# A macaron block on eight cores: LayerNorm in halves, input blocks contiguous in HBM, a shorter cosine, one cut moved to GpSimd, and a new order of steps

## The chip, the cores and the metric

The kernel runs on the 8 cores of one Trainium2 chip. The metric is the device time of the slowest core in microseconds (us); the number given for a kernel is the median of its runs. The cores don't talk to each other: each gets its own copy of the inputs, with its own 128 rows first, and writes its own 128 rows of the output.

## The reference, cut to what matters

The input x has 1024 rows of 256. Three residual sub-blocks follow one another, each with a LayerNorm ahead of it:

```python
x = x + 0.5 * ffn(layernorm(x), w_router, w_gate, w_up, w_down)
x = x + attention(layernorm(x), basis_*, phase_*, amp_*)
x = x + 0.5 * ffn(layernorm(x), w_router, w_gate, w_up, w_down)
# ffn: top 2 of 8 experts by softmax of their scores, silu(gate) * up of 96 each, down
# attention: 16 heads of 16; every projection is (x @ basis.T) @ (amp * cos(phase)).T
# layernorm: (x - mean) / sqrt(var + 1e-5)
```

## The kernel before, in words

**Work and tiles.** Rows are 8 tiles of 128, in two blocks of four tiles (512 columns once transposed). A core computes the first ffn and the keys and values for all 8 tiles, since its queries need them, and everything after that only for its own tile 0. Exactness comes from splitting each float32 operand into a high part (a cast to the matmul's 32-bit format) and a low part (the operand minus the high part); a product is three products of parts. So each weight block has a SPLIT step: ScalarE copies the high part (L521), GpSimd subtracts the low part (L464).

**The order.** The list `stages` (L64 to L107) gives one order of steps. Each engine walks the whole list and issues its own share of each step, in that order; semaphores join the engines. An instruction that waits holds up everything behind it on its engine. The steps named later: STATS (VectorE, sums of one tile, L637), LN (VectorE finishes mean and variance, L641 to L653; GpSimd raises to the power -0.5, L458), XN (normalised x: VectorE tiles 0 and 1 of a block, L666; ScalarE tiles 2 and 3, L533), XT (TensorE transposes, L919; ScalarE takes the high part, L527; VectorE the low, L725), G and U (gate and up products, L883), WEIGH, HI, LO (routing weight by GpSimd, high part by ScalarE, low part by VectorE, L444, L509, L709), DOWN (L996), HOLO (cosine of the phases times amp, L798 to L800), KEY (a key projection, L1027, and its first cut to bfloat16 by ScalarE, L553, with the rest by VectorE, L749), KEY_REST (second cut by ScalarE, L559; third cut by VectorE, L759), MAX (a head's scores and their row maximum, L1077 and L804), PARTS (the maximum cut in two by GpSimd, L493 and L495), SCORES (scores again, transposed, L1099, and exp by ScalarE, L604), PV (L1117), WARM and WARM_X (products of the identity that nothing reads, L914; each shows as two matmuls of about 0.12 us at full clock).

**The loads.** SP issues all loads into one queue: x tiles 0 and 1 (L359), x tiles 2 and 3 (L360), the router, gate and up weights of the first third, phase, x tiles 4 to 7 (L368), the other weights. In HBM x is [128, 8 tiles, 256] float32: each of the 128 rows of a load takes 2 KB (4 KB in the last) out of a pitch of 8 KB; gate and up loads take 2 KB out of a pitch of 6 KB. The keys' cuts are copied by DMA from SBUF to SBUF into a stack that MAX reads (L394), 7 copies for each half of a block's heads, 6 of them of keys.

**The start.** For block 0, LN waits for all four tiles, then come power, XN, eight transposes, two high parts, and the first product G(0,0). It waits for the low part of the weights before its first matmul (L969). In VectorE's order the STATS of tile 4, and with it the wait for L368's load, stands ahead of block 0's low parts (L725). WARM_X stands ahead of XT on TensorE.

Of the kernel before, what the change touches and what calls it, by code (L numbers as in the profile page):

```python
# [36 lines left out]
def macaron_block(nc, x_in, w_gate, w_up, w_down, w_router, basis, basis_out, phase, amp, out):  # L37
    _, TILES, D = x_in.shape
    E = w_router.shape[2]
    CH = w_gate.shape[1]  # L40
# [23 lines left out]
    stages = [("SPLIT", "router", 0), ("STATS", 0, 0), ("STATS", 0, 1), ("STATS", 0, 2), ("LN", 0),  # L64
              ("SPLIT", "gate", 0), ("WARM", 15, 7), ("XN", 0), ("STATS", 1, 0), ("WARM_X", 18, 7), ("STATS", 1, 1),
              ("SPLIT", "up", 0), ("XT", 0), ("SPLIT", "gate", 1), ("STATS", 1, 2), ("LN", 1), ("G", 0, 0),
              ("G", 0, 1), ("SPLIT", "up", 1), ("ANGLE",), ("ROUTE", 0), ("SPLIT", "down", 0), ("U", 0, 0),
              ("SPLIT", "down", 1), ("U", 0, 1), ("G", 0, 2), ("SPLIT", "gate", 2), ("SPLIT", "up", 2), ("XN", 1),
# [4 lines left out]
              ("LO", 4), ("WEIGH", 5), ("SPLIT", "holo", 0), ("LO", 5), ("HI", 4), ("DOWN", 0, 0, 0), ("TOP", 1),  # L73
              ("DOWN", 0, 1, 0), ("DOWN", 0, 0, 1), ("HI", 5), ("DOWN", 0, 1, 1), ("STATS", 2, 0), ("U", 1, 1),
              ("G", 1, 1), ("SPLIT", "basis", 1), ("SPLIT", "holo", 1), ("SPREAD", 1), ("DOWN", 0, 2, 0),
              ("DOWN", 0, 2, 1), ("STATS", 2, 1), ("DOWN", 0, 3, 0), ("WEIGH", 6), ("WEIGH", 7), ("STATS", 2, 2),
              ("HI", 6), ("DOWN", 0, 3, 1), ("G", 1, 2), ("G", 1, 3), ("LN", 2), ("XN", 2), ("U", 1, 2), ("HI", 7),
              ("LO", 6), ("U", 1, 3), ("XT", 2), ("G", 1, 4), ("LO", 7), ("RES_Q",), ("HI", 8), ("LO", 8),
              ("RES_KV", 0), ("QUERY",), ("HI", 9), ("WEIGH", 8), ("LO", 9), ("WEIGH", 9), ("G", 1, 5),
              ("QUERY_REST",), ("U", 1, 4), ("WEIGH", 10), ("KEY", 0, 0), ("U", 1, 5), ("KEY_REST", 0, 0),  # L80
              ("KEY", 0, 1), ("WEIGH", 11), ("LO", 10), ("LO", 11), ("HI", 10), ("DOWN", 1, 0, 0), ("DOWN", 1, 1, 0),
              ("DOWN", 1, 0, 1), ("DOWN", 1, 1, 1), ("DOWN", 1, 2, 0), ("STATS", 3, 0), ("DOWN", 1, 2, 1), ("HI", 11),
              ("SPLIT", "basis_o", 0), ("STATS", 3, 1), ("KEY_REST", 0, 1), ("ONES",), ("STATS", 3, 2),
              ("DOWN", 1, 3, 0), ("DOWN", 1, 3, 1), ("LN", 3), ("WARM", 1, 2), ("WARM", 1, 2), ("PARTS", 0),
              ("VALUE", 0), ("PARTS", 1), ("MAX", 0), ("PARTS", 2), ("WARM", 3, 2), ("MAX", 1), ("MAX", 2),
              ("VALUE", 1), ("MAX", 3), ("WARM", 1, 2), ("XN", 3), ("MAX", 4), ("WARM", 2, 2), ("TURN_MAX", 0),
              ("MAX", 5), ("XT", 3), ("SCORES", 0), ("SCORES", 1), ("MAX", 6), ("MAX", 7), ("RES_KV", 1),
              ("SCORES", 2), ("TURN_MAX", 1), ("MAX", 8), ("SCORES", 3), ("MAX", 9), ("PARTS", 3), ("KEY", 1, 0),
              ("SCORES", 4), ("MAX", 10), ("KEY", 1, 1), ("MAX", 11), ("KEY_REST", 1, 0), ("SCORES", 5), ("VALUE", 2),
              ("MAX", 12), ("PV", 0), ("KEY_REST", 1, 1), ("SCORES", 6), ("MAX", 13), ("TURN_MAX", 2), ("OUT_W",),  # L90
              ("SCORES", 7), ("SCORES", 8), ("PV_OUT", 0), ("MAX", 14), ("MAX", 15), ("PV", 1), ("SCORES", 9),
              ("MAX", 16), ("SCORES", 10), ("MAX", 17), ("TURN_MAX", 3), ("MAX", 18), ("SCORES", 11), ("MAX", 19),
              ("SCORES", 12), ("VALUE", 3), ("MAX", 20), ("SCORES", 13), ("PARTS", 4), ("MAX", 21), ("SCORES", 14),
              ("MAX", 22), ("TURN_PV", 0), ("SCORES", 15), ("MAX", 23), ("TURN_MAX", 4), ("PV_OUT", 1), ("PV", 2),
              ("PARTS", 5), ("MAX", 24), ("PV_OUT", 2), ("SCORES", 16), ("SCORES", 17), ("MAX", 25), ("TURN_MAX", 5),
              ("MAX", 26), ("SCORES", 18), ("MAX", 27), ("SCORES", 19), ("PARTS", 6), ("PV", 3), ("PV_OUT", 3),
              ("MAX", 28), ("SCORES", 20), ("SCORES", 21), ("MAX", 29), ("TURN_PV", 1), ("MAX", 30), ("SCORES", 22),
              ("TURN_MAX", 6), ("MAX", 31), ("SCORES", 23), ("PARTS", 7), ("PV_OUT", 4), ("PV", 4), ("SCORES", 24),
              ("SCORES", 25), ("TURN_PV", 2), ("SCORES", 26), ("TURN_MAX", 7), ("TURN_PV", 3), ("SCORES", 27),
              ("MERGE",), ("PV_OUT", 5), ("PV", 5), ("SCORES", 28), ("SCORES", 29), ("PV_OUT", 6), ("TURN_PV", 4),  # L100
              ("PV", 6), ("TURN_PV", 5), ("SCORES", 30), ("SCORES", 31), ("TURN_PV", 6), ("AT", 0), ("PV", 7),
              ("WARM", 1, 4), ("TURN_PV", 7), ("PV_OUT", 7), ("X",), ("AT", 1), ("Y",), ("LN", 4), ("XN", 4),
              ("WARM", 5, 4), ("XT", 4), ("WARM", 3, 4), ("TOP", 2), ("ROUTE", 2), ("GATE2", 0), ("HID2", 0),
# [1100 lines left out]
```

## Time and profile before

| what | us |
|---|---|
| median of 3 runs (136.04 to 136.98) | 136.67 |
| the profiled execution, its own time | 135.91 |
| its span on cores 0 to 7 | 134.1, 131.9, 131.8, 134.1, 132.5, 132.4, 132.2, 132.8 |
| busy on core 0: TensorE, VectorE, ScalarE, GpSimd | 123.7, 94.2, 73.0, 51.8 |
| granted TensorE clock, every core | 1.0 |

The span runs from the first to the last instruction of a core; what lies around it is 1.8 us in this execution. TensorE's busy time is modelled from starts, so a matmul that waits shows as busy too.

### The profile page before, as it was taken

To read this page: it belongs to the slowest core of one execution; us is meant where nothing else is said; L and a number is where in the kernel's file an instruction comes from. 1 tells how busy PE (TensorE), PEld (TensorE's weight loads), DVE (VectorE), ACT (ScalarE), POOL (GpSimd) and SP (SyncE) were. 2 spreads that over 40 slices of the span, in tenths; PEclk is the share of its full clock that TensorE was granted. 3 is DMA by queue.
4 is the path that set the end of the run, shared out by engine and by line. 5 is a ranking of instruction groups with operands and counts; after the bars stand their busy time and mean duration, and the time that the engine had idled before them with its cause. 6 is when DMAs were issued, how large, how long until landed. Compare 5 with 4: busy or idle time off the path is not lost.

```text
span 134.1 us, 2800 instructions; the slowest of 8 cores (131.8 to 134.1 us)
## 1 busy us (share of the span) xinstructions
PE 123.7 (92%) x1038; PEld 100.8 (75%) x1038; DVE 94.2 (70%) x241; ACT 73.0 (54%) x145; POOL 51.8 (39%) x72
## 2 busy tenths in 40 slices
PE   5959999999999999999999998889999999889991
PEld 5949678777779899888898976546667667668981
DVE  0232999879999766486895598899798863535861
ACT  4006672673682051747566037799698899612340
POOL 4006879867998349380468031102002110001310
PEclk9999999999999999999999999999999999999999
DMA  2989940000500000000036740007730000000001
GB/s 79 66 197 406 343 181 0 5 2 0 136 21 5 0 0 2 12 0 0 5 98 177 200 121 5 0 0 190 205 82 0 5 0 5 0 5 0 0 0 42
DMA packets 7029, 8.70 MB, mean 65 GB/s; under 512 B 936, under 2 KB 5224, under 8 KB 7016
## 3 DMA queue, kind: packets, MB, share of 16 engines
q1 hardware_dynamic: 7016, 8.53, 23.4%
q8 instruction: 8, 0.13, 0.4%
q14 instruction: 5, 0.04, 0.1%
HBM read 4.27 MB, written 0.13 MB: 33 GB/s over the span
## 4 chain that ended last, share of the span: by engine, by line
PE 69%; DVE 9%; ACT 6%; DMA 6%; POOL 4%; issue 4%; SPq 0%; DVEq 0%; POOLq 0%
PE bank L883 23%; PE bank L996 10%; DMA x<-x_in 6%; PE bank L1117 5%; PE bank L902 5%; PE bank L1077 5%; PE bank L914 5%; PE bank L1099 4%; POOL feat L444 3%; PE bank L1144 3%; DVE big L709 2%; ACT many L604 2%; PE bank L1164 2%; PE bank L1086 2%; DVE neg_max L804 2%
## 5 line engine op out<-in xcount | busy, mean ns | idle before, releaser
L804 DVE TENSOR_REDUCE neg_max<-bank 128x1 f32<-128x512 f32 x32 | 20.9, 686 | 1.7 <-PE bank L1077 1.7
L444 POOL TENSOR_TENSOR feat<-feat,route_w 128x512 f32<-128x512 f32 x12 | 18.2, 1540 | 4.3 <-DVE feat L774 3.3
L604 ACT ACTIVATE many<-bank 128x512 f32<-128x512 f32 x32 | 18.0, 599 | 2.3 <-PE bank L1099 1.9
L996 PE MATMUL bank<-down_hi,big 128*128 128x256 f32 x96 | 18.5, 286 | 0.3 <-DVE big L709 0.2
L914 PE MATMUL bank<-ident 128*128 128x128 f32 x100 | 15.1, 309 | 3.0 <-POOL minus_half L429 1.5
L914 PEld LDWEIGHTS bank<-ident 128*128 128x128 f32 x100 | 14.3, 222 | 3.5 <-DMA x<-x_in 1.7
L996 PEld LDWEIGHTS bank<-down_hi,big 128*128 128x128 f32 x96 | 15.2, 187 | 1.0 <-DVE big L709 0.7
L581 ACT ACTIVATE feat<-bank 128x512 f32<-128x512 f32 x12 | 7.2, 599 | 13.9 <-PE bank L883 13.8
L996 PE MATMUL bank<-down_lo,big 128*128 128x256 f32 x48 | 13.4, 278 | 0.0
L637 DVE BATCH_NORM_STATS2 stats<-x 128x6 f32<-128x256 f32 x16 | 6.3, 419 | 9.6 <-DMA x<-x_in 9.5
L709 DVE TENSOR_TENSOR big<-feat,big 128x512 fp32r<-128x512 f32 x12 | 12.5, 1038 | 0.6 <-ACT big L509 0.2
L1077 PE MATMUL bank<-big,qs 96*128 96x512 bf16 x32 | 12.0, 386 | 0.3
L493 POOL CAST neg_cut<-neg_max 128x4 bf16<-128x4 f32 x8 | 1.9, 238 | 26.4 <-DVE neg_max L804 15.6
L1099 PE MATMUL bank<-qs,big 98*128 98x128 bf16 x128 | 11.3, 219 | 0.4 <-ACT many L604 0.4
L509 ACT CAST big<-feat 128x512 fp32r<-128x512 f32 x12 | 7.4, 621 | 7.6 <-POOL feat L444 7.6
L458 POOL TENSOR_TENSOR rstd<-var_eps,minus_half 128x4 f32<-128x4 f32 (+1 forms) x5 | 4.7, 944 | 17.2 <-DVE var_eps L651 11.4
L1099 PEld LDWEIGHTS bank<-qs,big 98*128 98x128 bf16 x128 | 8.7, 98 | 3.5 <-issue 1.7
L774 DVE TENSOR_TENSOR feat<-feat,bank 128x512 f32<-128x512 f32 x12 | 8.1, 682 | 1.6 <-PE bank L883 1.2
L1117 PE MATMUL bank<-many,v_mem 128*32 128x128 f32 x256 | 8.7, 276 | 0.5 <-ACT many L604 0.5
L996 PEld LDWEIGHTS bank<-down_lo,big 128*128 128x128 f32 x48 | 9.0, 188 | 0.1
L883 PE MATMUL bank<-xt_hi,gate_hi 128*128 128x512 f32 x24 | 8.1, 415 | 0.3 <-ACT xt_hi L527 0.3
L725 DVE TENSOR_TENSOR xt_lo<-bank,xt_hi 128x512 fp32r<-128x512 f32 (+2 forms) x11 | 6.1, 587 | 2.7 <-ACT xt_hi L527 2.7
(190 smaller groups left out, 271.4 us busy)
## 6 DMA issues: line engine op xcount, KB each, us to landing
big<-k_cut SPq DMA_DIRECT2D x24, 128.0 KB
many<-w_gate_in SPq DMA_DIRECT2D x3, 256.0 KB, 8.0
many<-w_up_in SPq DMA_DIRECT2D x3, 256.0 KB, 8.2
many<-w_down_in SPq DMA_DIRECT2D x1, 768.0 KB, 8.7
x<-x_in SPq DMA_DIRECT2D x2, 256.0 KB, 5.5
x<-x_in SPq DMA_DIRECT2D x1, 512.0 KB, 10.0
many<-v_mem SPq DMA_DIRECT2D x4, 128.0 KB, 2.4
qs<-q_cut SPq DMA_DIRECT2D x6, 64.0 KB, 2.0
```

Source lines behind the costliest of these rows:

```text
L444: pool.tensor_tensor(feat[:, n % NH, :], feat[:, n % NH, :], route_w[:, g % 2, :], ALU.mult).then_inc(weighed_s, 1)
L509: act.copy(hid[:, g % 2, 0, m, :], feat[:, n % NH, :]).then_inc(hid_hi_s, 1)
L604: act.activation(probs[:, n % PROBS, :], scores_b[n % 2], ACT.Exp, scale=SCALE).then_inc(scores_read, 1)
L709: dve.tensor_tensor(hid[:, g % 2, 1, m, :], feat[:, n % NH, :], hid[:, g % 2, 0, m, :].bitcast(F32), ALU.subtract).then_inc(hid_lo_s, 1)
L774: dve.tensor_tensor(feat[:, n % NH, :], feat[:, n % NH, :], ffn_banks(m)[1], ALU.mult).then_inc(gated_s, 1)
L804: dve.tensor_reduce(neg_max[:, n // GH, n % GH, :], max_b[n % 2], AX_X, ALU.max, negate=True).then_inc(max_read, 1)
L883: ins = pe.matmul(dst, stationary[a](dh), moving[b](dh), start=(c == 0), stop=(c == len(order) - 1))
L914: pe.matmul(banks8[st[2]][:, 0:P], ident[:, :], ident[:, :], start=True, stop=True)
L996: ins = pe.matmul(down_b[tile % 2][:, 0:D], hid[:, g, a, m, i * P:(i + 1) * P], (down_hi, down_lo)[b][:, m, :], start=(m == 0 and k == 0), ...
L1077: pe.matmul(max_b[i % 2], qs[0:PART_ROWS, h // HALF, h % HALF, :], ks[b][0:PART_ROWS, h, :], start=True, stop=True).then_inc(max_full, 1)
L1099: ins = pe.matmul(scores_b[i % 2][:, kt * P:(kt + 1) * P], ks[b][:, h, kt * P:(kt + 1) * P], qs[:, h // HALF, h % HALF, :], start=True, st ...
L1117: ins = pe.matmul(pv_b[g % 2][32 * j:32 * j + 32, 0:P], v1[:, b * BT + kt, hg * GH + j, :], probs[:, (GH * g + j) % PROBS, kt * P:(kt + 1) ...
```

## The change

- **LayerNorm in halves.** LN, XN and XT of the four block norms are done for two tiles at a time. LN(l, h) finishes the variance of two tiles, GpSimd's power takes 2 columns, XN does one tile on VectorE and one on ScalarE, XT one group of four transposes into one bank, with one high and one low part of [128, 2 x 256]. Power, variance and shift instructions double in number; high and low parts stay as many.
- **G of block 0** waits for the high part of its weights first, and for the low part only ahead of its third matmul. RES_Q waits for the first half of x alone.
- **Loads.** x is laid out in HBM as [4 pairs of tiles, 128, 2, 256], gate and up as [3, 128, 2, 2, 128]: each load of two tiles or of a third is one contiguous 256 KB. The load of tiles 4 to 7 becomes 256 pieces of 2 KB where it was 128 of 4 KB. The router's load moves behind the first gate and up loads.
- **HOLO** drops one instruction (L799): cos is kept as sine squared minus one half, times amp, and the factor of -0.5 goes into the softmax scale and the ones beside the values.
- **KEY_REST of block 1** is subtracted by GpSimd instead of VectorE.
- **The order** is new throughout; WARM_X has 10 products where it had 18, and two WARM(1, 2) are gone.

```diff
@@ loads
-            sp.dma_start(x[:, 0:2, :], x_in[:, 0:2, :]).then_inc(x_first_s, 16)
-            sp.dma_start(x[:, 2:BT, :], x_in[:, 2:BT, :]).then_inc(x_in_s[0], 16)
-            sp.dma_start(router_in[:, :, :], w_router).then_inc(router_in_s, 16)
+            sp.dma_start(x[:, 0:2, :], x_in[0]).then_inc(x_first_s, 16)
+            sp.dma_start(x[:, 2:BT, :], x_in[1]).then_inc(x_in_s[0], 16)
             for k in range(3):
                 two = slice(2 * k, 2 * k + 2)
-                sp.dma_start(gate_in[:, two, :, :], w_gate[:, two, :, :]).then_inc(gate_in_s[k], 16)
-                sp.dma_start(up_in[:, two, :, :], w_up[:, two, :, :]).then_inc(up_in_s[k], 16)
+                sp.dma_start(gate_in[:, two, :, :], w_gate[k]).then_inc(gate_in_s[k], 16)
+                sp.dma_start(up_in[:, two, :, :], w_up[k]).then_inc(up_in_s[k], 16)
                 if k == 0:
+                    sp.dma_start(router_in[:, :, :], w_router).then_inc(router_in_s, 16)
                     sp.dma_start(phase_in, phase.rearrange("p w o -> p (w o)")).then_inc(phase_in_s, 16)
-                    sp.dma_start(x[:, BT:TILES, :], x_in[:, BT:TILES, :]).then_inc(x_in_s[1], 16)
+                    sp.dma_start(x[:, BT:TILES, :].rearrange("p (k i) d -> p k i d", i=PAIR),
+                                 x_in[BT // PAIR:PAIRS].rearrange("k p i d -> p k i d")).then_inc(x_in_s[1], 16)
@@ GpSimd
+                elif st[0] == "KEY_REST" and st[1] == 1:
+                    whole = whole_of(st)
+                    parts, width = cut_of(whole)
+                    pool.wait_ge(k_cut_s, 2 + st[2])
+                    pool.wait_ge(cut_second_s, cut_no[whole] + 1)
+                    pool.wait_ge(k_stack_s[0][st[2]], 16 * K_LOADS)
+                    pool.tensor_tensor(parts[2], cut_rest[:, cut_no[whole] % CUTS, 0:width], parts[1], ALU.subtract
+                                       ).then_inc(k_cut_s, 1)
@@ VectorE
-                    link(dve.tensor_scalar(cos_n, cos_t, -2.0, 1.0, ALU.mult, ALU.add))
-                    dve.tensor_tensor(cos_t, cos_n, amp_in, ALU.mult).then_inc(holo_s, 1)
+                    dve.scalar_tensor_tensor(out=cos_t, in0=cos_t, scalar=-0.5, in1=amp_in,
+                                             op0=ALU.add, op1=ALU.mult).then_inc(holo_s, 1)
...
+                dve.wait_ge(rstd_s, half_no(l, hf) + 1)
+                i = hf * HT
+                tile = l % BLOCKS * BT + i
+                dve.scalar_tensor_tensor(out=shift_x[:, hf:hf + 1], in0=mean_var[:, i + 1:i + 2, 0], scalar=-1.0,
+                                         in1=rstd[:, i + 1:i + 2], op0=ALU.mult, op1=ALU.mult).then_inc(shift_x_s, 1)
+                dve.tensor_scalar(xn[:, tile, :], x[:, tile, :], mean_var[:, i, 0:1], rstd[:, i:i + 1],
+                                  ALU.subtract, ALU.mult).then_inc(xn_s, 1)
@@ TensorE, G
-                        lo_ready(pe, "gate", m // 2)
+                        pe.wait_ge(w_hi_s, w_no[("SPLIT", "gate", m // 2)] + 1)
@@ the start of the new order, and its steps around block 1's keys
+    stages = [("STATS", 0, 0), ("LN", 0, 0), ("STATS", 0, 2), ("WARM", 15, 7), ("XN", 0, 0), ("LN", 0, 1),
+              ("SPLIT", "router", 0), ("SPLIT", "gate", 0), ("XN", 0, 1), ("XT", 0, 0), ("SPLIT", "up", 0),
+              ("WARM_X", 10, 7), ("STATS", 1, 0), ("LN", 1, 0), ("XT", 0, 1), ("SPLIT", "gate", 1), ("STATS", 1, 2),
+              ("G", 0, 0), ("LN", 1, 1), ("G", 0, 1), ("XN", 1, 0), ("SPLIT", "up", 1), ("ANGLE",), ("U", 0, 0),
...
+              ("SCORES", 3), ("MAX", 9), ("TURN_MAX", 1), ("KEY", 1, 0), ("MAX", 10), ("SCORES", 4), ("SCORES", 5),
+              ("MAX", 11), ("KEY", 1, 1), ("KEY_REST", 1, 0), ("PV", 0), ("PV_OUT", 0), ("SCORES", 6), ("VALUE", 2),
+              ("MAX", 12), ("PARTS", 3), ("MAX", 13), ("TURN_MAX", 2), ("MAX", 14), ("KEY_REST", 1, 1), ("SCORES", 7),
```

## Rows read from the trace of the kernel before

**Rows 1.** Cores view: span from first to last instruction, mean granted TensorE clock.
```profile
core 0: 134.1 us, clock 1.000
...
core 6: 132.2 us, clock 1.000
core 7: 132.8 us, clock 1.000
```

**Rows 2.** Windows, core 0: stretch, length, busy by engine, clock, DMA share, GB/s.
```profile
4.00:6.00 2.00, 2.00 (x12) 2.00 (x11) 0.75 (x2) 0.00 (x0) 0.00 (x0) 1.00 0.84 52
6.00:8.00 2.00, 1.32 (x11) 1.13 (x10) 0.00 (x0) 0.00 (x0) 0.00 (x0) 1.00 0.83 101
```

**Rows 3.** Windows, core 6, same stretches.
```profile
4.00:6.00 2.00, 2.00 (x12) 2.00 (x11) 1.55 (x5) 0.20 (x1) 0.22 (x1) 1.00 0.97 215
6.00:8.00 2.00, 2.00 (x18) 2.00 (x18) 0.82 (x7) 0.67 (x2) 1.04 (x2) 1.00 0.87 273
```

**Rows 4.** Windows, core 7, two later stretches.
```profile
8.00:10.00 2.00, 2.00 (x20) 2.00 (x19) 0.58 (x2) 1.86 (x4) 1.28 (x2) 1.00 0.92 260
10.00:12.00 2.00, 2.00 (x20) 2.00 (x19) 0.00 (x0) 0.00 (x0) 1.23 (x1) 1.00 0.95 235
```

**Rows 5.** Timeline, core 0: start, us, engine, line, operation, idle before.
```profile
8.82 0.75 DVE L637 BATCH_NORM_STATS2 stats<-x 128x6 f32<-128x256 f32 x2 [3.90 <-DMA x<-x_in]
...
8.84 4.29 PE L914 MATMUL bank<-ident 128*128 128x128 f32 x36 [1.52 <-DMA x<-x_in]
...
10.02 0.17 DVE L653 TENSOR_SCALAR var_eps<-mean_var 128x4 f32<-128x4 f32 x1
...
13.58 0.75 DVE L637 BATCH_NORM_STATS2 stats<-x 128x6 f32<-128x256 f32 x2 [1.43 <-DMA x<-x_in]
...
14.25 1.27 DVE L725 TENSOR_TENSOR xt_lo<-bank,xt_hi 128x512 fp32r<-128x512 f32 x2
...
15.54 0.63 PE L883 MATMUL bank<-xt_lo,gate_hi 128*128 128x512 f32 x2
...
16.00 0.62 PE L883 MATMUL bank<-xt_hi,gate_hi 128*128 128x512 f32 x2
```

**Rows 6.** Timeline, core 6.
```profile
5.16 0.75 DVE L637 BATCH_NORM_STATS2 stats<-x 128x6 f32<-128x256 f32 x2 [0.24 <-DMA x<-x_in]
...
9.92 0.75 DVE L637 BATCH_NORM_STATS2 stats<-x 128x6 f32<-128x256 f32 x2 [1.43 <-DMA x<-x_in]
...
14.38 0.62 PE L883 MATMUL bank<-xt_hi,gate_hi 128*128 128x512 f32 x2
```

**Rows 7.** Timeline, core 7.
```profile
12.20 0.75 DVE L637 BATCH_NORM_STATS2 stats<-x 128x6 f32<-128x256 f32 x2 [3.62 <-DMA x<-x_in]
...
14.93 0.62 PE L883 MATMUL bank<-xt_hi,gate_hi 128*128 128x512 f32 x2
```

**Rows 8.** Groups by line and form, core 0: busy us, mean ns, idle before.
```profile
L804 DVE TENSOR_REDUCE neg_max<-bank 128x1 f32<-128x512 f32 x32 | 20.9, 686 | 1.7 <-PE bank L1077 1.7
...
L533 ACT ACTIVATE xn<-x,shift_x,rstd 128x256 f32<-128x256 f32 x8 | 4.4, 593 | 0.8 <-DVE shift_x L662 0.8
...
L458 POOL TENSOR_TENSOR rstd<-var_eps,minus_half 128x4 f32<-128x4 f32 x4 | 4.2, 1043 | 5.9 <-DVE var_eps L653 5.8
...
L759 DVE TENSOR_TENSOR k_cut<-cut_rest,k_cut 128x512 bf16<-128x512 f32 x4 | 2.7, 683 | 0.0
...
L485 POOL TENSOR_TENSOR q_cut<-cut_rest,q_cut 128x256 bf16<-128x256 f32 x1 | 0.7, 677 | 4.9 <-ACT q_cut L559 4.9
...
L458 POOL TENSOR_TENSOR rstd<-var_eps,minus_half 128x1 f32<-128x1 f32 x1 | 0.5, 547 | 11.4 <-DVE var_eps L651 11.4
...
L799 DVE TENSOR_SCALAR v_mem<-v_mem 128x512 f32<-128x512 f32 x1 | 0.4, 429 | 0.0
```

**Rows 9.** Windows, core 0, inside the attention.
```profile
88.00:98.00 10.00, 9.44 (x123) 6.28 (x124) 8.98 (x15) 8.43 (x18) 1.17 (x4) 1.00 0.54 146
```

**Rows 10.** Chain that ended last, core 0: start, us, what.
```profile
89.47 0.69 DVE cut_rest L749
```

More of the change, by code:

```diff
@@ L59, in macaron_block @@
     PARTS2 = [slice(m, m + CH // 3) for m in range(0, CH, CH // 3)]
-    SCALE = 1.0 / HD ** 0.5
+    HOLO_BY = -0.5
+    SCALE = 1.0 / (HD ** 0.5 * HOLO_BY ** 2)
     assert (TILES, D, HARM, BW, SUB, PART_ROWS) == (8, 256, 64, 512, 16, 96)
[L64 to L68, printed above, removed]
[4 rows of a table removed]
[L73 to L103, printed above, removed]
[4 rows of a table removed]
@@ L112, in macaron_block @@
     for st in stages:
-        for part in range(1 if st == ("XT", 4) else 0 if st == ("TOP", 2) else parts_of.get(st[0], 0)):
+        for part in range(0 if st == ("TOP", 2) else parts_of.get(st[0], 0)):
             t_no[st + (part,)] = len(t_no)
@@ L120, in macaron_block @@
     h_no = {}
-    highs_of = {"XT": DH, "AT": 1, "RES_KV": 2, "RES_Q": 1, "OUT_W": 1, "HT": 1}
+    highs_of = {"XT": 1, "AT": 1, "RES_KV": 2, "RES_Q": 1, "OUT_W": 1, "HT": 1}
     for st in stages:
-        for part in range(1 if st == ("XT", 4) else highs_of.get(st[0], 0)):
+        for part in range(highs_of.get(st[0], 0)):
             h_no[st + (part,)] = len(h_no)
@@ L293, in block_of, with half_no @@
             return slice(b * BW, (b + 1) * BW)
[L295 to L296 removed]
+        HALVES = 2
+        HT = BT // HALVES
+        def half_no(l, hf=0):
+            return HALVES * l + hf
         def split_of(st, part):
             if st[0] == "XT" and st[1] < 4:
[L301 to L302 removed]
+                at = (st[1] % BLOCKS * BT + st[2] * HT) * P
+                return xt_hi[:, :, at:at + HT * P], xt_lo[:, :, at:at + HT * P]
             if st[0] == "HT":
@@ L522, in _ @@
                 elif kind in ("XT", "AT", "HT", "OUT_W"):
-                    for part in range(DH if kind == "XT" and st[1] < 4 else 1):
+                    for part in range(1):
                         n = t_no[st + (part,)]
@@ L644, in variance @@
                     link(dve.bn_stats(stats[:, 0, :], y_b))
-                nt = len(tiles_of(l))
-                for i in range(nt):
+                    at = slice(0, 1)
+                for i in range(at.start, at.stop):
                     ins = dve.bn_aggr(mean_var[:, i, :], stats[:, i, :])
@@ L716, in _ @@
                 elif kind == "LN":
-                    variance(st[1])
+                    variance(*st[1:])
                 elif kind == "XN":
-                    normal_x(st[1])
+                    normal_x(*st[1:])
                 elif kind in ("XT", "AT", "HT", "OUT_W"):
-                    for part in range(DH if kind == "XT" and st[1] < 4 else 1):
+                    for part in range(1):
                         n = t_no[st + (part,)]
@@ L750, in _ @@
                                       ).then_inc(t_free[t_bank[n]], 1)
-                elif kind == "KEY_REST":
+                elif kind == "KEY_REST" and st[1] == 0:
                     whole = whole_of(st)
@@ L882, in product, with turned_parts, hi_wait, lo_wait @@
                         lo_wait(dh)
+                    if low_weights and (a, dh) == (1, 0):
+                        lo_ready(pe, *low_weights)
                     ins = pe.matmul(dst, stationary[a](dh), moving[b](dh), start=(c == 0), stop=(c == len(order) - 1))
                 return ins
-            def turned_parts(st):
+            def turned_parts(st, halves=range(HALVES)):
                 def use(dh):
-                    return ("AT", dh, 0) if st[0] == "AT" else ("XT", 4, 0) if st == ("XT", 4) else st + (dh,)
-                return lambda dh: pe.wait_ge(hi_s, h_no[use(dh)] + 1), lambda dh: freed(pe, t_no[use(dh)])
+                    if st[0] == "AT":
+                        return [("AT", dh, 0)]
+                    if dh > 0:
+                        return []
+                    return [("XT", 4, 0)] if st == ("XT", 4) else [st + (hf, 0) for hf in halves]
+                def hi_wait(dh):
+                    for u in use(dh):
+                        pe.wait_ge(hi_s, h_no[u] + 1)
+                def lo_wait(dh):
+                    for u in use(dh):
+                        freed(pe, t_no[u])
+                return hi_wait, lo_wait
             def xt(at):
```

122 lines of the change are left out of this document (71 added, 51 removed), and 17 rows, old and new, of the table stages.

## The prediction

> **What bounds the kernel now.** I read the cores view first: the metric is the slowest core, and core 0 stands at 134.1 us, core 6 at 132.2, core 7 at 132.8 [rows 1]; of the others core 3 is like core 0, and the rest lie at 131.8 to 132.5 (the table of spans). All run at full clock, so the difference is no clock. Then the timelines of the start, on three cores. The second product of block 0, G(0,1), starts at 16.00 on core 0, 14.38 on core 6 and 14.93 on core 7 [rows 5, 6, 7]. Span less that start is 118.1, 117.8 and 117.9 us. So everything behind G(0,1) takes the same 118.0 us on each core, and the slowest core is slow by its start alone.
>
> What makes the start late is the loads. On core 0 the sums of tile 2 begin at 8.82, released by the x load, on core 6 at 5.16; the sums of tile 4 begin at 13.58, 9.92 and 12.20, each released by its load [rows 5, 6, 7]. The windows show why: from 4 to 8 us core 0 moves 52 and 101 GB/s with its DMA engines 84% busy, core 6 moves 215 and 273 [rows 2, 3]. The engines work all the time and get little.
>
> In the body TensorE is the bound. In the attention VectorE is close to it: from 88 to 98 us TensorE is busy 9.44 of 10, VectorE 8.98, GpSimd 1.17 [rows 9], and the chain of waits passes through VectorE's cut of the keys at 89.47 [rows 10]. A gap of TensorE there often ends in VectorE.
>
> **The start, with the loads as they land today.** VectorE sets the earliest G(0,1). Today, on core 0: sums of tiles 4 and 5 from 13.58 (0.75), low parts from 14.25 (1.27), the low products from 15.54, G(0,1) at 16.00 [rows 5]: landing plus 2.42. In the new order VectorE has STATS(1,0) and LN(1,0) ahead of XT(0,1)'s low part. That is sums 0.75, then the two aggregates and the variance: 9.57 to 10.19 is 0.62 for four aggregates and the variance [rows 5], I take 0.45 for two. Then one low part, 1.27 / 2 = 0.64, a semaphore 0.04, and the two low products 0.46: 2.35 in all. So with today's landings core 0 starts G(0,1) at 15.9 instead of 16.0, and core 7, whose landing is 12.20, at 14.6 instead of 14.93. The two halves of the LayerNorm and the eight WARM_X products taken away (8 x 2 x 4.29 / 36 = 1.9 us of TensorE [rows 5]) help only where the landing leaves room.
>
> **The start, with earlier landings.** Core 6 is the example. Sums of tile 2 at 5.16, of tile 4 at 9.92. WARM_X falls from 36 to 20 matmuls: 1.9 less ahead of the transposes, but both halves must be transposed and cast before G(0,0) where today the first of two parts was enough: 0.5 back. VectorE: the first half's low part about 10.0 to 10.7, then sums, aggregates and variance to 12.0 (it comes behind the low part, not at the landing), second low part to 12.7, G(0,1) at 13.2 instead of 14.38. So about 13.2 is the floor, and 1.2 us is what halves and shorter warming give on a core with good loads. The halves' normalisation is one tile of 0.59 on ScalarE where it was two [rows 8]. The power of two columns is in no row: 1.04 for four and 0.55 for one [rows 8], I take 0.72, between both by columns; it lies beside warming.
>
> **Do the landings move?** The trace has no load of x from contiguous blocks. Bounds: nothing, or core 0 becomes core 6, 16.0 to 13.2, a gain of 2.8. Between: core 7 has a good beginning and a slow stretch later (260 and 235 GB/s from 8 to 12 us [rows 4]), landing 12.20, G(0,1) at 14.6 after the change. Of eight cores one or two will have such a stretch, so I take 14.6 for the slowest: a gain of 1.4 from the landing on cores 0 and 3. For it: the slow stretch of core 0 falls on the x loads, the ones with the widest pitch (8 KB). Against: core 6 reads the same pitch at 215 GB/s and more, and core 7 has its slow stretch in other loads.
>
> The Trainium skill, "DMA: Bandwidth & Descriptors", section on latency and other measured facts, speaks against it: a copy loses from the row pitch when that is a large power of two, with half a MiB still at full rate and a loss from 2 MiB up. By that rule a pitch of 8 KB costs nothing and the gain of 1.4 would be nil. It is the first rival below; no row here shows a contiguous x load.
>
> Smaller costs here: the router's load now comes behind gate and up, and ScalarE's queue has its copy ahead of the first gate split and of XN(0,1). Up to half a microsecond per 256 KB behind x; TensorE has WARM_X in that time (20 x 0.12 = 2.4), so I count nothing, and 0.7 if that cover is short. G waits for its low weights two matmuls later: nothing, since the low part of x comes last. The last x load has twice the pieces at the same bytes: within 0.1.
>
> **The body to the attention.** TensorE-bound with small gaps; the order changes them in both directions. HOLO loses 0.43 of VectorE [rows 8]. The halves add a variance (0.17 [rows 5]) and a shift of like size four times each, 1.4 us in all, and four powers: 8 x 0.72 - 4 x 1.04 = 1.6 us of GpSimd. They lie beside products. I take 0, bounds -0.8 to +0.8.
>
> **The attention.** Two third parts leave VectorE: 2 x 0.68 = 1.37 us [rows 8], where VectorE is 90% busy [rows 9] and the 32 maxima alone are 20.9 us [rows 8]. GpSimd takes over: 0.68 for 256 columns [rows 8], so 1.35 for 512, twice VectorE's price, on an engine with 8.8 of 10 us free [rows 9]. The stack of keys gets its last third 0.7 later; the PARTS step ahead of KEY_REST(1,1) on GpSimd waits for MAX 15, so that half waits too, but it is needed only from MAX 24 on. Half of 1.37 reaches TensorE, since MAX after MAX is what it waits for about half the time: 0.7 gained. Moving XN(3,0) ahead and dropping two WARM(1, 2) gives 0.1, the extra small instructions take 0.2. Sum 0.6, bounds -1.0 (the keys' stack late at MAX 16) to +1.5.
>
> The Trainium skill, "GPSIMD Engine Reference", specifications, says that GpSimd shares its SBUF port with VectorE when that reads two SBUF inputs. By this the MAX reductions, which read PSUM, lose nothing; were they slowed too, two stretches of 1.35 would take back about 1.4. No row above shows a MAX beside GpSimd's subtraction.
>
> **The sum.** Profiled execution 135.91 = 134.1 + 1.8. After: 14.6 + 118.0 - 0.6 + 1.8 = 133.8, which is 2.1 less. The runs' median is 136.67, 0.8 above this execution, by later landings still, as I suppose, since the start is all that differs from core to core; if half of that goes too, 133.8 + 0.4 = 134.2 us. That is the forecast. 1% is 1.4 us, about what a measurement of this kernel can tell from no change.
>
> **Rivals.**
> - *The layout gives nothing* (the landings stay). Then only the body and the attention count: 136.67 - 0.6 = 136.1, within 1%. Speaks for it: core 6's rate with the old layout. Range 135.3 to 137.0.
> - *Loads later than now.* Gate and up are read today with a pitch of 6 KB, no power of two; as blocks their rows follow at 2 KB, a power of two as x's 8 KB is, and if that is what hurts, these 512 KB fall to the rate that x has on core 0, about 100 GB/s, instead of 250 or more. Price 5.1 - 2.0 = 3.1 us on the landing of tile 4: 136.1 + 3.1 = 139.2, slower. It decides from a loss of 2.0 us. Against it: core 6 reads x itself, pitch 8 KB, at over 200 GB/s [rows 3].
> - *The new order gives back what the start gains:* a stall at MAX 16 or behind the second power, 1.5 us. 134.2 + 1.5 + 0.6 = 136.3, no change.
>
> **How the numbers follow.** Forecast 0.50 (own range 132.3 to 135.3), layout gives nothing 0.28, order gives back 0.12, loads later 0.10. Of the forecast's case nine tenths lie below 135.3; some of the second case does too, with its attention gain at the upper bound. Faster by over 1% 0.55, within 1% 0.33, slower 0.12. The range 132.3 to 137.2 leaves out the slower case and the best of the first.
>
> **What would show it.** Right: on the slowest core, the sums of tile 2 begin by 6.5 us and those of tile 4 by 12.3; over 150 GB/s from 4 to 6 us on every core; G(0,1) by 14.6; span less that start 117.4; MAX starts follow each other more closely from 88 to 98. Wrong: a core still at 100 GB/s from 4 to 8 us with G(0,1) near 16; a span less G(0,1) of 118 or more; an idle TensorE ahead of MAX 16 that ends in a DMA.

## The result and the profile after

The changed kernel takes 138.26 us (median of 4 runs, 137.65 to 139.47); the kernel before beside it takes 136.37. The ratio is 1.014, 95% interval 1.010 to 1.018: slower, and outside the range. The ratios count only executions within 1.5% of the fastest of their kernel and without a die at a lower clock, which takes some 10 us more and comes with the kernel before too; the medians count all.

The cores view of the kernel after (the profiled execution, 138.6 us):

```profile
core 0: 132.0 us, clock 1.000
core 3: 133.6 us, clock 0.987
core 4: 136.8 us, clock 0.963
core 6: 134.0 us, clock 0.985
core 7: 133.0 us, clock 0.987
```

Before, all clocks were 1.000 [rows 1]. Now core 0, the slow one of before, is at 132.0, and the slowest core is one whose TensorE clock was not full all the time. In each of the four executions several cores show between 0.963 and 0.987. The kernel before isn't free of it: in 13 of 76 further executions beside the experiments one or two of its cores show 0.985 to 0.987. Windows of core 4 (stretch, its length, busy time of TensorE, its weight loads, VectorE, ScalarE, GpSimd, granted clock, DMA share, GB/s) show where:

```profile
12.00:14.00 2.00, 1.13 (x5) 0.64 (x5) 1.93 (x8) 0.62 (x1) 0.88 (x2) 1.00 1.03 346
14.00:16.00 2.00, 2.00 (x6) 1.56 (x7) 1.93 (x8) 0.60 (x1) 1.89 (x2) 0.58 1.05 316
16.00:18.00 2.00, 2.00 (x6) 1.57 (x6) 1.86 (x5) 0.71 (x2) 0.54 (x1) 0.57 0.71 239
...
40.00:42.00 2.00, 1.17 (x7) 1.04 (x8) 2.00 (x3) 1.19 (x3) 2.00 (x3) 0.90 0.00 0
42.00:44.00 2.00, 2.00 (x9) 1.98 (x10) 1.87 (x2) 0.88 (x2) 1.61 (x1) 0.50 0.04 8
44.00:46.00 2.00, 2.00 (x11) 2.00 (x11) 1.68 (x17) 0.00 (x0) 0.56 (x1) 0.50 0.00 0
```

The clock falls twice to its lower level (0.5, 1.2 GHz), each time behind a stretch in which TensorE stood idle: about 14 to 18 us, and about 42 to 49 us. The timeline of TensorE there (start, duration, line, operation, and in brackets the idle time and what ended it) names the waits:

```profile
11.84 0.70 PE L900 MATMUL bank<-xt_hi,gate_hi 128*128 128x512 f32 x2 [0.77 <-ACT xt_hi L544]
...
13.88 0.82 PE L900 MATMUL bank<-xt_lo,gate_hi 128*128 128x512 f32 x2 [0.87 <-DVE xt_lo L742]
14.50 1.05 PE L900 MATMUL bank<-xt_hi,gate_hi 128*128 128x512 f32 x2
...
40.83 0.39 PE L1027 MATMUL bank<-down_hi,big 128*128 128x256 f32 x1 [1.07 <-DVE big L726]
```

Two waits lie around G(0,0) (0.77 us for the high part of x, where the kernel before had 0.33, and 0.87 for the low part), one in DOWN(0,0,0) (1.07 us for a low part of the hidden values). From 14.50 on, two matmuls take 1.05 us where they took 0.62 [rows 5]. VectorE's timeline shows why the low part is late:

```profile
11.90 0.75 DVE L654 BATCH_NORM_STATS2 stats<-x 128x6 f32<-128x256 f32 x2 [0.86 <-DMA x<-x_in]
...
13.05 0.68 DVE L742 TENSOR_TENSOR xt_lo<-bank,xt_hi 128x512 fp32r<-128x512 f32 x1
```

It stands behind the sums of tile 4, which wait for their load, as the prediction described; what was not asked is what TensorE's idle time does to its clock.

On cores 0 to 2 TensorE also waits ahead of XT(0,1), for ScalarE's half of XN(0,1). ScalarE's queue has the cast of the router's weights ahead of it, and the router's load now comes behind gate and up. ScalarE and TensorE on core 1:

```profile
9.66 0.20 ACT L538 CAST router<-router_in 128x16 fp32r<-128x16 f32 x1 [3.33 <-DMA router_in<-w_router_in]
...
11.03 0.63 PE L931 MATMUL bank<-ident,xn 128*128 128x128 f32 x4 [1.68 <-ACT xn L551]
```

None of the runs below in the old order, where the router's load comes first, shows such a wait; no run puts that load alone back in its place.

To see where the time went, each core's span is cut at four starts read from its timelines: the second product G(0,1), the first matmul of DOWN, the first and the last maximum (L819, L804 before). In us, full-clock cores, and core 4:

| stretch | before, core 0 | after, core 0 | after, core 4 |
|---|---|---|---|
| to G(0,1) | 16.00 | 14.07 | 14.50 |
| to first DOWN | 23.02 | 22.14 | 23.63 |
| to first MAX | 39.23 | 40.89 | 43.75 |
| to last MAX | 29.74 | 29.52 | 29.52 |
| to the end | 26.11 | 25.38 | 25.40 |
| span less G(0,1) | 118.10 | 117.93 | 122.30 |

The start did gain: G(0,1) is at 13.5 to 15.0 on all eight cores, 13.8 to 16.0 before. The falls cost core 4 1.5 and 2.9 us. And on a core at full clock the rest gained almost nothing: 0.8 us lost ahead of the first MAX, 0.2 and 0.6 to 0.7 won behind it.

### The profile page after: what moved, and what is told of

Its sections match the earlier page's. It is cut to its first block, busy times and chain, and to the rows that moved or that the text cites. A ratio compares the mean times of both kernels' runs of the same rounds, so it can differ in the third digit from the quotient of the medians.

```text
span 136.8 us, 2793 instructions; the slowest of 8 cores (131.7 to 136.8 us)
## 1 busy us (share of the span) xinstructions
PE 125.2 (92%) x1018; PEld 103.2 (75%) x1018; DVE 96.5 (71%) x246; ACT 73.3 (54%) x145; POOL 55.2 (40%) x78
## 4 chain that ended last, share of the span: by engine, by line
PE 66%; DVE 10%; DMA 6%; POOL 6%; issue 4%; ACT 4%; SPq 2%; DVEq 0%; ACTq 0%
PE bank L900 22%; PE bank L1027 10%; DMA x<-x_in 6%; PE bank L1148 6%; PE bank L1130 6%; POOL feat L452 5%; PE bank L1108 5%; PE bank L931 4%; PE bank L1175 3%; PE bank L989 2%; PE bank L1195 2%; DVE big L726 1%; PE bank L1117 1%; PE bank L943 1%; DVE stats L654 1%
## 5 line engine op out<-in xcount | busy, mean ns | idle before, releaser
L819 DVE TENSOR_REDUCE neg_max<-bank 128x1 f32<-128x512 f32 x32 | 20.5, 684 | 2.3 <-PE bank L1108 2.1
L1027 PE MATMUL bank<-down_hi,big 128*128 128x256 f32 x96 | 20.6, 303 | 1.4 <-DVE big L726 1.4
L1027 PEld LDWEIGHTS bank<-down_hi,big 128*128 128x128 f32 x96 | 16.8, 205 | 2.3 <-DVE big L726 2.0
L466 POOL TENSOR_TENSOR rstd<-var_eps,minus_half 128x2 f32<-128x2 f32 (+1 forms) x9 | 7.1, 793 | 20.4 <-DVE var_eps L669 10.9
L943 PE MATMUL bank<-ident 128*128 128x128 f32 x80 | 13.3, 327 | 1.5 <-POOL minus_half L437 1.5
L1027 PE MATMUL bank<-down_lo,big 128*128 128x256 f32 x48 | 14.2, 296 | 0.0
L943 PEld LDWEIGHTS bank<-ident 128*128 128x128 f32 x80 | 12.6, 241 | 1.8 <-POOL minus_half L437 1.5
L1130 PEld LDWEIGHTS bank<-qs,big 98*128 98x128 bf16 x128 | 8.2, 97 | 4.3 <-issue 2.1
L1027 PEld LDWEIGHTS bank<-down_lo,big 128*128 128x128 f32 x48 | 9.9, 206 | 0.1
L900 PE MATMUL bank<-xt_lo,gate_hi 128*128 128x512 f32 x24 | 8.1, 419 | 0.9 <-DVE xt_lo L742 0.9
```

What stands on the lines that cost most here:

```text
L819: dve.tensor_reduce(neg_max[:, n // GH, n % GH, :], max_b[n % 2], AX_X, ALU.max, negate=True).then_inc(max_read, 1)
L900: ins = pe.matmul(dst, stationary[a](dh), moving[b](dh), start=(c == 0), stop=(c == len(order) - 1))
L943: pe.matmul(banks8[st[2]][:, 0:P], ident[:, :], ident[:, :], start=True, stop=True)
L1027: ins = pe.matmul(down_b[tile % 2][:, 0:D], hid[:, g, a, m, i * P:(i + 1) * P], (down_hi, down_lo)[b][:, m, :], start=(m == 0 and k == 0), ...
L1130: ins = pe.matmul(scores_b[i % 2][:, kt * P:(kt + 1) * P], ks[b][:, h, kt * P:(kt + 1) * P], qs[:, h // HALF, h % HALF, :], start=True, st ...
```

## The experiments

All ratios are against the kernel before on the same chip; its median was 135.96 to 136.32 there.

**Contiguous loads alone.** The kernel before with only the layout and its loads changed.

```diff
-            sp.dma_start(x[:, 0:2, :], x_in[:, 0:2, :])
+            sp.dma_start(x[:, 0:2, :], x_in[0])
-                sp.dma_start(gate_in[:, two, :, :], w_gate[:, two, :, :])
+                sp.dma_start(gate_in[:, two, :, :], w_gate[k])
```

> The kernel before with the contiguous load blocks alone (its order, whole-block LayerNorm, WARM_X 18 kept; router load stays where it was). Theory (the layout is good, the loss comes from TensorE's clock falling in gaps of the new order): sums of tile 2 start by 5.5 us on every core, G(0,1) by 15.0, granted clock 1.0 on all cores, time 134.3 to 135.8, below the kernel before. Rival (the layout itself costs): the median lies above 137.

134.72 us, ratio 0.992 (0.989 to 0.996). G(0,1) starts at 13.8 to 14.9 on the eight cores; everything behind it is as before (23.0, 39.2 to 39.5, 29.7, 26). The last of them is core 7:

```profile
14.86 0.63 PE L885 MATMUL bank<-xt_hi,gate_hi 128*128 128x512 f32 x2
```

The layout is worth 1.3 us by itself. Which part of it, the x loads or the weights', the pitch or the contiguity, was not taken apart. And it gives the same start as the changed kernel has (13.5 to 15.0), without halves and with 36 warming matmuls.

**More warming in the changed kernel.** WARM_X 18 for 10.

> The kernel after with WARM_X back at 18 products. Theory (TensorE's idle time ahead of G(0,0) and inside it lets the clock fall near 14 us): the gap ahead of G(0,0) closes, falls near 14 us become rare, the falls near 41 us stay as they are; median 136.3 to 137.8. Rival (the falls have nothing to do with these gaps): as many falls near 14 us as before, and the median is 138.3 or later.

137.37 us, 1.011 (1.007 to 1.015). No fall near 14 us in the profiled execution, but four cores fall near 41 us. So the start is only half of it. The wait for the high part did not close as I expected, it is 0.77 us on all eight cores; what is gone is the wait for the low part (0.38 us on core 4, under 0.3 elsewhere).

**Filling the waits.** The changed kernel, and at each of the three waits some products of the identity that nothing reads: three (six matmuls) behind XT(0,1), three ahead of G(0,0)'s low products, four ahead of the wait in DOWN(0,0,0). They take the place of waiting and change no result.

```diff
+("WARM", 3, 5) behind ("XT", 0, 1)
                     elif lo_wait and b:
+                        if fill and dh == 0:
+                            warm(fill, 5)
                         lo_wait(dh)
...
+                        if (tile, part) == (0, 0) and m in (3,):
+                            warm(4, 5)
                         if i == 0:
                             pe.wait_ge(hid_lo_s, CH * g + m + 1)
```

> The kernel after with products of the identity that nothing reads in the gaps of TensorE: 3 ahead of G(0,0), 3 ahead of its low products, 4 ahead of the wait for the fourth low part in DOWN(0,0,0). Theory (both falls, near 14 us and near 41 us, come from TensorE's gaps there): mean granted clock 1.0 on nearly all cores in nearly all runs, spans 131.7 to 133, median 133.8 to 135. Rival (falls come from something else): clocks of 0.96 to 0.99 on several cores as in the kernel after, median over 137.5.

134.39 us, 0.990 (0.986 to 0.994). Nothing was taken away and G(0,1) is where it was (13.7 to 14.4); only TensorE was kept at work, and 3.9 us are back. The cores view of this kernel:

```profile
core 0: 132.3 us, clock 1.000
core 1: 131.8 us, clock 0.999
...
core 4: 132.5 us, clock 1.000
```

**XT(0,1) ahead of the sums of tile 4.** The second low part then needn't wait for the last x load.

> The kernel after with XT(0,1) ahead of STATS(1,0) and LN(1,0), so that the low part of x no longer waits for the load of tiles 4 to 7. Theory: the low products follow at once, G(0,1) starts at 13.0 instead of 13.5 to 14.5, falls near 14 us become fewer, those near 41 us stay; median 136.5 to 138. Rival (the load is not what G(0,0) waits for): G(0,1) as before.

142.66 us in the profiled execution, 145.98 as the median of four. The other three don't count for a ratio, so there is none; 142.66 is far outside what I expected. G(0,1) did start earlier, at 12.5 to 13.3 on seven cores. On core 5 it starts at 17.67: the router's load lets ScalarE's cast begin at 11.74 only, TensorE waits 3.07 us for XN, and its clock falls. On the seven, U(0,1) then comes before VectorE is ready for it (core 0, timeline of TensorE, then its windows):

```profile
21.64 1.03 PE L900 MATMUL bank<-xt_hi,up_hi 128*128 128x512 f32 x2 [1.82 <-DVE feat L789]
```

```profile
20.00:22.00 2.00, 0.36 (x1) 0.33 (x2) 2.00 (x3) 1.07 (x3) 2.00 (x2) 0.95 0.00 0
22.00:24.00 2.00, 2.00 (x6) 1.32 (x4) 0.49 (x3) 1.57 (x4) 1.41 (x3) 0.50 0.00 0
```

An earlier start handed TensorE a longer wait (1.8 to 2.1 us on the seven), and on cores 0, 4 and 6 the lower clock right behind it; on the seven G(0,1) to first DOWN is 24.2 to 28.9 us for 22.14.

**Which wait brings which fall.** The filling at the start alone, and the filling in DOWN alone.

> The changed kernel with filling products only in the two gaps ahead of and inside G(0,0) (3 after XT(0,1), 3 before the low products), none in the gap of DOWN(0,0,0). Theory (each gap of TensorE brings its own fall of the clock): no core falls to half clock between 13 and 18 us, one to four cores still fall between 40 and 50 us for 3 to 7 us; median 136 to 137.8. Rival (only the start matters, the later falls are a consequence of it): no fall anywhere, 134.0 to 134.8.

136.9 us, 1.004 (1.000 to 1.008). In the profiled execution three cores fall near 41 us and a fourth near 44, as expected of the gap in DOWN. That fourth, core 1, fell near 17 us too, which was not expected. Its last x load came late, so the six unread matmuls were over long before the low part was there:

```profile
13.96 0.75 DVE L654 BATCH_NORM_STATS2 stats<-x 128x6 f32<-128x256 f32 x2 [3.55 <-DMA x<-x_in]
...
15.93 0.70 PE L906 MATMUL bank<-xt_lo,gate_hi 128*128 128x512 f32 x2 [2.84 <-DVE xt_lo L742]
```

> The changed kernel with filling products only in the gap of DOWN(0,0,0) (4 before its fourth hidden tile). Theory: no fall between 40 and 50 us, falls between 13 and 18 us remain on one or more cores in some of the executions; median 135 to 137.5. Rival (the later gap alone matters): 134.0 to 134.8 with no fall.

134.78 us, 0.991 (0.987 to 0.995). No fall near 41 us in the profiled execution; one core, 6, falls near 14.6 us, with stretches like those of core 4 above:

```profile
14.00:16.00 2.00, 2.00 (x6) 1.57 (x7) 1.93 (x8) 0.60 (x1) 1.90 (x3) 0.58 0.86 282
```

So each wait has its own fall. With the start filled, all eleven executions have cores between 0.963 and 0.987; with DOWN filled, five of nine have none below 0.997. The fall behind DOWN's wait is the frequent one.

**The third parts on VectorE again,** filling as in the run at 134.39.

> The changed kernel with both sets of filling products, the third parts of block 1's keys made by VectorE again at the same places in the order. By the prediction's term this costs 0.7 us: 135.1. Theory now (in the attention TensorE and ScalarE pace what VectorE leaves, and span less G(0,1) did not move): within 0.3 us of 134.4. Rival: 135.1 or more.

134.84 us, 0.991 (0.988 to 0.994). That is 0.45 above 134.39, a little more than the 0.3 I allowed, but the term itself is read from the stretch: first to last MAX is 29.57 us for 29.52, so moving two subtractions of 0.68 us off VectorE saves 0.05. In this profiled execution G(0,1) starts up to 15.0, for 14.4 there. In the group view of the kernel after, GpSimd's subtractions take 1.16 us where the prediction had 1.35, and the maxima are unharmed:

```profile
L819 DVE TENSOR_REDUCE neg_max<-bank 128x1 f32<-128x512 f32 x32 | 20.5, 684 | 2.2 <-PE bank L1108 2.1
...
L512 POOL TENSOR_TENSOR k_cut<-cut_rest,k_cut 128x512 bf16<-128x512 f32 x2 | 2.3, 1156 | 0.0
```

**The old layout under the new order,** filling as before; then with 36 warming matmuls as well.

> The changed kernel with both sets of filling products, but x, gate and up lie in HBM as in the kernel before (pitch of 8 KB and 6 KB). Theory (contiguous blocks bring the landings forward on the slow cores by one to two us): the slowest core starts G(0,1) near 15.5 to 16 again, median 135.3 to 136. Rival (the new order alone brings the gain): 134.2 to 134.7.

137.74 us, 1.013 (1.008 to 1.019): more than expected. G(0,1) starts at 13.6 to 17.7, and three cores fall between 9 and 15 us.

> The changed kernel with both sets of filling products, the old load layout, and the warming ahead of XT(0,1) at 36 matmuls again. With 20 the old layout gave 137.74 with falls between 9.5 and 14.6 us. Theory (late landings with short warming leave TensorE idle, that made the difference): no fall ahead of 15 us, slowest core by landing alone, 135.3 to 136.3. Rival (the falls come from the late landings in any case): 137 or more.

141.05 us, 1.036 (1.031 to 1.040). My reading of the run before was wrong: more warming made it worse. TensorE's timeline on core 4, where the first x load lands at 6.75:

```profile
9.82 0.94 PE L935 MATMUL bank<-ident,xn 128*128 128x128 f32 x4 [2.29 <-ACT xn L549]
10.56 5.54 PE L947 MATMUL bank<-ident 128*128 128x128 f32 x36
```

In the new order WARM_X stands behind the first half's transposes. It can't cover the wait for x ahead of them; the clock falls in that wait, and the 36 matmuls, 4.18 us at full clock on core 0, take 5.54 and hold back XT(0,1). The fall is not all of it: cores 5 and 6 stayed at 1.000, waited 2.99 and 1.88 us for XN and started G(0,1) at 17.8 and 17.7, for 19.4 on core 4. Behind a late first half the 36 matmuls are simply in the way. The new order needs the early loads.

**Casts of basis and down ahead of XT(1,0),** start filled, DOWN not.

```diff
-("XT", 1, 1), ("HOLO",), ("LO", 0), ("SPLIT", "basis", 0), ("U", 0, 4), ("SPLIT", "down", 2), ("WEIGH", 0),
+("TOP", 0), ("SPLIT", "basis", 0), ("SPLIT", "down", 2), ("XT", 1, 0), ... ("LO", 0), ("U", 0, 4), ("WEIGH", 0),
```

> The changed kernel with the filling products of the start, none in the gap of DOWN(0,0,0), and there the order mended instead: the casts of basis and of the last third of down (SPLIT basis 0, SPLIT down 2) stand ahead of XT(1,0) and XT(1,1), as they stood ahead of all waiting work in the kernel before. Theory (the gap at DOWN(0,0,0) comes from GpSimd waiting 2.35 us for ScalarE's cast of basis, so that the six weighings begin 1.3 us late): the six weighings begin about 1 us earlier, no wait of TensorE over 0.4 us between 36 and 42 us, no fall near 41 us, median 134.0 to 134.8. Rival (something else paces the low parts): gap and falls stay, 136 to 137.

135.64 us, 0.997 (0.995 to 1.000). Another miss. GpSimd's timeline, after (core 0) and here (core 0):

```profile
27.83 0.74 POOL L472 TENSOR_TENSOR basis_lo<-v_mem,basis_hi 128x256 fp32r<-128x256 f32 x1 [2.35 <-ACT basis_hi L538]
28.52 1.30 POOL L472 TENSOR_TENSOR down_lo<-many,down_hi 128x512 fp32r<-128x512 f32 x1
29.77 10.23 POOL L452 TENSOR_TENSOR feat<-feat,route_w 128x512 f32<-128x512 f32 x6
```

```profile
29.96 9.89 POOL L452 TENSOR_TENSOR feat<-feat,route_w 128x512 f32<-128x512 f32 x6 [2.88 <-ACT route_w L591]
```

The wait for the cast is gone, and a wait for the spread routing weights is in its place: less G(0,1), the weighings begin 16.2 us later for 15.7. The wait in DOWN shrank from 1.07 to 0.75 us, since DOWN itself began 1 us later, and the falls went on.

**The old order between G(0,1) and DOWN(0,0,0),** start filled, DOWN not, halves and cosine kept.

> The changed kernel with the filling products of the start, none at DOWN(0,0,0), and the steps between G(0,1) and DOWN(0,0,0) in the order of the kernel before (halves and shorter cosine kept). Theory (the new order of these steps opened the gap at DOWN(0,0,0)): no wait of TensorE over 0.4 us from 36 to 42 us, no fall near 41 us, 134.0 to 134.9. Rival (the halves themselves, or the earlier start of TensorE against VectorE, open it): waits of 0.7 us or more and falls near 41 us stay, 135.5 to 137.

134.42 us, 0.987 (0.982 to 0.992). Windows of core 0, after and here:

```profile
36.00:38.00 2.00, 1.69 (x11) 1.25 (x9) 2.00 (x3) 1.12 (x2) 2.00 (x2) 1.00 0.00 0
38.00:40.00 2.00, 1.09 (x8) 0.96 (x8) 2.00 (x3) 1.14 (x2) 2.00 (x3) 1.00 0.00 0
```

```profile
36.00:38.00 2.00, 1.96 (x10) 1.37 (x9) 2.00 (x4) 1.95 (x4) 2.00 (x2) 1.00 0.00 0
38.00:40.00 2.00, 1.88 (x16) 1.55 (x14) 2.00 (x4) 0.68 (x2) 2.00 (x2) 1.00 0.00 0
```

The timeline marks no wait of TensorE there any more, and there is no fall. G(0,1) to first MAX is 62.2 us, for 63.0 after and 62.25 before, and span less G(0,1) is 117.1 to 117.3 on all eight cores. So it is the order of these 40-odd steps that opened the gap, and not the halves. The new order puts HOLO beside GpSimd's weighings: its two instructions, 1.97 us here, are 3.49 after (1.83 and 1.66; before, three of 0.68, 0.43 and 1.68). Whether that or another of the moves weighs most was not taken apart.

**Shorter warming in the old order,** with contiguous loads.

> The kernel before with contiguous load blocks and the warming ahead of block 0's transposes cut from 36 matmuls to 20 as in the change; order and whole LayerNorm as before. Theory (less warming leaves TensorE idle until VectorE and ScalarE have the normalised tiles, and the clock falls after that): TensorE idle about 2 us between 8 and 12 us, falls to half clock before 18 us on one or more cores, median 135.2 to 137.5. Rival (only the new order's gaps bring falls): no fall, 134.5 to 135.0.

134.26 us, 0.986 (0.981 to 0.991), faster than I expected, 133.63 at best. Falls there are: in one of four executions, which took 135.93 and isn't in the ratio, two cores fell, here core 4:

```profile
13.52 1.19 PE L885 MATMUL bank<-xt_lo,gate_hi 128*128 128x512 f32 x2 [0.71 <-DVE xt_lo L727]
14.51 1.05 PE L885 MATMUL bank<-xt_hi,gate_hi 128*128 128x512 f32 x2
```

I had expected 2 us of idle time between 8 and 12 us; there it was 0.33, and 0.71 more ahead of the low part (on core 5, which fell too, 0.40 and 1.70; core 7 had 0.33 and 1.08 and did not fall). G(0,1) starts at 12.6 to 14.5 where contiguous loads alone had 13.8 to 14.9. The cut is worth half a microsecond to one, and carries a risk.

**The third parts on GpSimd in the old order,** with contiguous loads.

> The kernel before with contiguous load blocks and the third parts of block 1's keys made by GpSimd; nothing else. The prediction's term gives 0.7 us: 134.0. Theory now (VectorE is not what ends TensorE's waits there, ScalarE and TensorE follow at once): 134.4 to 135.0, like contiguous blocks alone (134.72).

140.92 us, 1.036 (1.033 to 1.040), the largest miss. GpSimd's timeline on core 1, and TensorE's:

```profile
94.77 0.19 POOL L495 CAST neg_cut<-neg_max 128x4 bf16<-128x4 f32 x1 [4.14 <-DVE neg_max L813]
95.04 0.20 POOL L497 TENSOR_TENSOR neg_cut<-neg_max,neg_cut 128x4 bf16<-128x4 f32 x1
95.19 2.38 POOL L506 TENSOR_TENSOR k_cut<-cut_rest,k_cut 128x512 bf16<-128x512 f32 x2
```

```profile
98.66 0.61 PE L1086 MATMUL bank<-big,qs 96*128 96x512 bf16 x1 [3.91 <-DMA big<-k_cut]
```

In the old list PARTS 3, which waits for MAX 15, stands ahead of both subtractions. They begin at 95.19, their copies into the stack follow, and MAX 16 waits 3.91 us; then the clock falls on all eight cores. Of the 6.1 us that first to last MAX is longer here, 3.9 are the wait; the other 2.2 I put down to the lower clock behind it.

> The kernel before with contiguous load blocks and the third parts of block 1's keys made by GpSimd, as in the run at 140.92, but with GpSimd's PARTS 3, which waits for MAX 15, put behind both of them. Theory (the 3.9 us wait of MAX 16 for the stack of keys came from that place in GpSimd's queue alone): no wait of MAX 16 for a DMA, no fall at 98 us, 134.2 to 135.0, no more than 0.3 us below contiguous blocks alone. Rival (the prediction's 0.7 us is there once the queue is right): 133.7 to 134.1.

With PARTS 3 behind them (they then begin at 90.22) the median of all six executions is 135.41 us; the ratio is 0.988 (0.983 to 0.992), which is 134.7 us and as expected. There is no wait at MAX 16 on seven of the eight cores, and first to last MAX is 29.52 us for 29.72 with contiguous loads alone: a term of 0.2, not 0.7. On core 2 the copies still come late and the clock falls behind the wait (32.2 us from first to last MAX):

```profile
95.33 0.39 PE L1086 MATMUL bank<-big,qs 96*128 96x512 bf16 x1 [1.29 <-DMA big<-k_cut]
```

Its subtractions began at 89.87, earlier than on any other core, so the lateness is in the copies; why was not looked into. The move leaves the stack of keys barely in time in this order.

**The start alone,** then with the rest.

> The kernel before with contiguous load blocks, the warming cut to 20 matmuls (134.26 alone, with a fall of the clock behind two waits of G(0,0) in one of four executions), and unread products in the two waits: 2 x 2 after the transposes, 3 x 2 ahead of the low products. Theory: no falls, 133.5 to 134.2, faster than the kernel before by 1.5% or more. Rival (the filling takes back what the shorter warming gave): 134.5 to 135.0.

133.74 us, 0.984 (0.979 to 0.990), as expected: filling keeps the gain of the shorter warming and its waits bring no fall.

> Contiguous load blocks, whole LayerNorm, warming cut to 20 with unread products in the two waits of G(0,0), the old order up to QUERY_REST, from there the order of the change with the third parts of block 1's keys on GpSimd; cosine as before. Theory (the terms add: from the last MAX to the end 0.6 us less, from the first to the last MAX 0.2 us less, the body as before, the start as in the run at 133.74): span less G(0,1) near 117.2, no falls, 132.6 to 133.3, the fastest of all. Rival (the attention's new order needs the halves of block 1's LayerNorm): the first MAX later by 0.5 us or more, 133.5 or more.

133.56 us, 0.982 (0.978 to 0.985), the lowest median, though its interval overlaps that of the run before, and 0.26 us above the range that I gave. Last MAX to the end is 25.4 to 25.6 us for 26.0, 0.4 to 0.6 of the 0.6 in the sum; first to last MAX is 29.77 for 29.72, so that term didn't come along in this list. The first MAX is no later, so it isn't the rival's reason.

## Why the prediction was wrong

- **The step that failed** is in "Smaller costs" and in the halves' paragraph: TensorE has WARM_X in that time, "so I count nothing", and the eight products taken away were a gain of 1.9 us of TensorE. That all cores ran at full clock was read as a fact of the machine; it held, nearly always, because TensorE was kept busy. The changed kernel waits for 0.77 and 0.87 us around G(0,0) and 1.07 in DOWN(0,0,0), on some cores up to 1.68 behind the router's load, and pays 1.5 to 2.9 us for a fall behind such waits. "0.5 back" for casting both halves had the right size as plain time (0.77 for 0.33); its effect on the clock was missing. By the Trainium skill, "TensorE: Matmul & The Clock Gate", Part 1, the array's clock is half when it has been idle and full when it has been busy; the windows agree on the two levels, 0.50 and 1.00 with nothing between but mixed stretches.
- **With the waits filled** the kernel takes 134.39, beside the forecast of 134.2, in part by luck. The slowest core starts G(0,1) at 14.4 for 14.6, but takes 118.1 us behind it for the 117.4 forecast, and the 0.4 that was added for later landings (from a median of three, 136.67, where the kernel before has about 136.1) didn't come. "A span less G(0,1) of 118 or more" was the prediction's own sign of being wrong.
- **"I take 0" for the body** was mis-sized. It cost 0.8 us of plain waiting (63.0 for 62.25), at the far bound of the range given for it, and the fall near 41 us beside that, for which there was no term. HOLO, counted as 0.43 less of VectorE, took 3.49 us for 2.79.
- **The start** came near in size (G(0,1) on core 0 at 14.07, slowest core 14.97, forecast 14.6), but by the landings alone. The first x tiles land by 4.1 us on every core (3.7 to 6.0 before), and the sums of tile 4 begin by 12.0 (by 13.6 before; on core 6, which was early, at 12.01 for 9.92). The halves give nothing that shows: whole blocks with contiguous loads have the same start, and with 20 warming matmuls a better one, 12.6 to 14.5, while the floor of 13.2 worked out for the halves was reached on no core of the changed kernel. One sign did not hold: from 4 to 6 us six of the eight cores move 115 to 147 GB/s and not over 150, after 236 to 296 in the two us before.
- **The layout.** The prediction cited the Trainium skill, "DMA: Bandwidth & Descriptors", latency and other measured facts: a loss only from pitches of 2 MiB, which would make the layout worth nothing. The measurement decides otherwise: 1.3 us by itself, in the old order.
- **The attention.** The sum 0.6 came, 0.8 in fact, but by luck, as it was not where it was put: 0.05 to 0.2 from the third parts, and 0.6 to 0.7 behind the last MAX, in the new order of the end, which had no term. "Half of 1.37 reaches TensorE" was wrong. Core 0 after, beside [rows 9]:

```profile
88.00:98.00 10.00, 9.28 (x130) 6.48 (x127) 7.88 (x13) 8.89 (x19) 2.99 (x6) 1.00 0.56 149
```

  VectorE is relieved, 7.88 us for 8.98, ScalarE has 8.89 for 8.43. That ScalarE's exponentials and TensorE itself then set the pace is my reading; no run shows it. PARTS ahead of KEY_REST was seen and judged harmless for the new list. It was; in the old list it costs 6 us.
- **The port.** By the Trainium skill, "GPSIMD Engine Reference", specifications, GpSimd contends with VectorE where VectorE has two SBUF inputs. The trace agrees in both directions: the maxima, which read PSUM, stay at 684 ns (686 in [rows 8]), while HOLO's first product, two SBUF inputs, goes from 0.68 to 1.83 us beside GpSimd.
- **Rivals.** The layout that gives nothing, and loads later than now, fell. The third, an order that gives back what the start gains, came nearest, but its price was a stall alone (136.3), and it was put at MAX 16 and behind the second power; the waits were in DOWN(0,0,0) and around G(0,0), and the clock made them dear. None of the rivals had the fall of the clock.

## What to carry to other kernels

A granted clock of 1.000 in a profile is not a given: when a change takes warming away or opens waits on TensorE, even of about a microsecond, give the fall of the clock a term of its own, and look at TensorE's waits one by one, not at the sum of its busy time. Where a wait can't be removed, unread products that end before it does cost nothing, and here gave back 3.9 us; products that outlast it hold up the work behind them. A load that moves back in the queue is priced by everything behind its first user on that user's engine. And a step moved to another engine is priced by what stands ahead of it in that engine's queue: the same two subtractions cost nothing in one list and 6 us in another.
